# Attention A of a three-stage transformer kernel: scores on 32 rows of TensorE, the causal mask moved from TensorE to VectorE and GpSimd

## The edit

The queries and keys of the first pass lie in partitions 0 to 23 and those of the second in partitions 64 to 90, and each score matmul reads these rows alone, so that it uses one group of 32 rows of the array (row group 0 or 2). The stacks are no longer zeroed, but those of the second pass's keys are set to one, by VectorE. The mask matmuls go. In the first pass the last unit of each query tile, which holds the diagonal, has its maximum taken by one VectorE instruction that adds the triangle (behind zeros, in `upper`), writes the sum back to PSUM and accumulates the maximum; the other units keep the plain reduction. In the second pass the scores go unmasked to ScalarE, and GpSimd zeroes the lower triangle of the diagonal block of `pt` afterwards; the product of that tile waits for it.

```diff
--- before.py
+++ after.py
@@ -36,6 +36,7 @@
 A_D = 4
 A_ROWS = A_D * len(A_TERMS)
 A_K = A_ROWS + 3
+SIDE2 = 64
 LAG = 3
 RING1, RING2 = 3, 3
 TURN_OUT_AT, TURN_MAX_AT = 2, 6
...
@@ -296,6 +297,8 @@
             units1 = [(i, c, min(c + BANK, (i + 1) * P)) for i in range(NT) for c in range(0, (i + 1) * P, BANK)]
             units2 = [(i, max(i * P, c), c + BANK) for i in range(NT) for c in range(0, T, BANK) if c + BANK > i * P]
             n1, n2 = len(units1), len(units2)
+            first_unit = {i: n for n, (i, _, _) in reversed(list(enumerate(units2)))}
+            last_unit = {i: n for n, (i, _, _) in enumerate(units2)}
             pt_bufs = 4
             with ExitStack() as ctx:
                 def sem(name):
...
@@ -307,8 +310,7 @@
                 k2 = [sb(f"aa_k2_{i}", [P, T], BF16, ctx=ctx) for i in range(2)]
                 pt = [sb(f"aa_pt{i}", [P, T], ctx=ctx) for i in range(pt_bufs)]
                 vst = [sb(f"aa_vst{i}", [P, NT, 32], ctx=ctx) for i in range(2)]
-                masks = sb("aa_masks", [P, 2, P], ctx=ctx)
-                maskb = sb("aa_maskb", [P, 2, P], BF16, ctx=ctx)
+                upper = sb("aa_upper", [P, BANK], ctx=ctx)
                 identb = sb("aa_identb", [P, P], BF16, ctx=ctx)
                 pmax = sb("aa_pmax", [P, CH, NT], ctx=ctx)
                 negmax = sb("aa_negmax", [P, NT], ctx=ctx)
...
@@ -353,31 +355,29 @@
                 with nc.Block() as block:
                     @block.sync
                     def _(sp):
-                        sp.dma_start(masks[:], io["masks"].rearrange("m p n -> p m n")).then_inc(masks_in, 16)
-
                         sp.wait_ge(cleared, 1)
-
-                        def load(head, q, k, done):
+                        sp.dma_start(upper[:, BANK - P:], io["masks"][0]).then_inc(masks_in, 16)
+
+                        def load(head, q, k, row, done):
                             for side, dst in (("q", q), ("k", k)):
                                 src = parts_a[side][ds(head, 1)].rearrange("a e r t -> (a e r) t")
-                                sp.dma_start(dst[0:A_ROWS, :], src).then_inc(done, 16)
+                                sp.dma_start(dst[row:row + A_ROWS, :], src).then_inc(done, 16)
 
                         def load_max(head, par):
 
                             sp.wait_ge(m_row, head + 1)
-                            sp.dma_start(q2[par][A_ROWS:A_K, :].rearrange("a (t n) -> a t n", n=P), mrow[:]).then_inc(m_in, 16)
+                            sp.dma_start(q2[par][SIDE2 + A_ROWS:SIDE2 + A_K, :].rearrange("a (t n) -> a t n", n=P), mrow[:]).then_inc(m_in, 16)
 
                         for g in range(2):
-                            load(g, q1[g], k1[g], in1[g])
-
-                        sp.wait_ge(cleared2, 2)
+                            load(g, q1[g], k1[g], 0, in1[g])
+
                         for g in range(2):
-                            load(g, q2[g], k2[g], in2[g])
+                            load(g, q2[g], k2[g], SIDE2, in2[g])
                         load_max(0, 0)
                         for g in range(2):
 
                             sp.wait_ge(ready1, n1 * (g + 1))
-                            load(g + 2, q1[g], k1[g], in1[g])
+                            load(g + 2, q1[g], k1[g], 0, in1[g])
 
                         def step(s, par, half):
                             if has_head(s, 1):
...
@@ -385,11 +385,11 @@
                             if has_head(s, 4):
 
                                 sp.wait_ge(ready1, n1 * (s + 3))
-                                load(s + 4, q1[par], k1[par], in1[par])
+                                load(s + 4, q1[par], k1[par], 0, in1[par])
                             if has_head(s, 2):
 
                                 sp.wait_ge(ready2, n2 * (s + 1))
-                                load(s + 2, q2[par], k2[par], in2[par])
+                                load(s + 2, q2[par], k2[par], SIDE2, in2[par])
 
                         for k in range(0, H // 2 - 2):
                             step(k * 2, 0, k)
...
@@ -400,8 +400,9 @@
                     @block.vector
                     def _(dve):
                         link = Linked(dve, clear_steps)
-                        for stack in q1 + k1:
-                            nc.vector.memset(stack[:].bitcast(mybir.dt.uint32), 0)
+                        nc.vector.memset(upper[:], 0.0)
+                        for stack in k2:
+                            nc.vector.memset(stack[SIDE2:SIDE2 + A_K, :], 1.0)
                         for v in vst:
                             link(nc.vector.memset(v[:], 0.0))
                             nc.vector.memset(v[:, :, HD], 1.0)
...
@@ -409,9 +410,9 @@
                         nc.vector.memset(zeros[:], 0.0)
                         nc.vector.memset(rsum[:], 0.0).then_inc(cleared, 1)
 
+                        nc.vector.tensor_copy(identb[:], identf[:]).then_inc(consts, 1)
+
                         dve.wait_ge(masks_in, 16)
-                        nc.vector.tensor_copy(maskb[:], masks[:])
-                        nc.vector.tensor_copy(identb[:], identf[:]).then_inc(consts, 1)
 
                         def normalise(head):
 
...
@@ -427,8 +428,13 @@
                             for n, (i, c0, c1) in enumerate(units1):
 
                                 dve.wait_ge(ready1, head * n1 + (n + 1))
-                                nc.vector.tensor_reduce(pmax[:, c0 // BANK, i:i + 1], ps1[(head * n1 + n) % RING1][:, 0:c1 - c0], AX,
-                                                        ALU.max).then_inc(taken1, 1)
+                                scores, most = ps1[(head * n1 + n) % RING1][:, 0:c1 - c0], pmax[:, c0 // BANK, i:i + 1]
+                                if c1 == (i + 1) * P:
+                                    step = nc.vector.tensor_tensor_reduce(scores, scores, upper[:, BANK - (c1 - c0):],
+                                                                          1.0, 2 * MASKED, ALU.add, ALU.max, most)
+                                else:
+                                    step = nc.vector.tensor_reduce(most, scores, AX, ALU.max)
+                                step.then_inc(taken1, 1)
                                 if n == NORMALISE_AT and before is not None:
                                     normalise(before)
 
...
@@ -455,14 +461,15 @@
 
                     @block.gpsimd
                     def _(pool):
-                        for stack in q2 + k2:
-                            last = nc.gpsimd.memset(stack[:].bitcast(mybir.dt.uint32), 0)
-                        last.then_inc(cleared2, 1)
-
-                        pool.wait_ge(cleared2, 1)
-                        for stack in k2:
-                            last = nc.gpsimd.memset(stack[0:A_K, :], 1.0)
-                        last.then_inc(cleared2, 1)
+                        nothing = nc.gpsimd.to_reg(0.0)
+
+                        def mask_diagonal(head, i):
+                            unit = head * n2 + first_unit[i]
+
+                            pool.wait_ge(exped, unit + 1)
+                            block = pt[i % pt_bufs][:, i * P:(i + 1) * P]
+                            nc.gpsimd.affine_select(block, block, [[1, P]], ALU.is_ge, nothing, base=0,
+                                                    channel_multiplier=-1).then_inc(causal, 1)
 
                         pool.wait_ge(cleared, 1)
 
...
@@ -495,6 +502,8 @@
 
                                     nc.gpsimd.tensor_tensor(word[:], zeros[:, 0:1], zeros[:, 0:1], ALU.add)
                                 copy_values(s + 1, 1 - par)
+                            for i in range(NT):
+                                mask_diagonal(s, i)
                             if has_head(s, 2):
                                 split_max(s + 2)
 
...
@@ -540,14 +549,6 @@
                     def _(pe):
 
                         pe.wait_ge(consts, 1)
-                        last_unit = {i: n for n, (i, _, _) in enumerate(units2)}
-
-                        def masked(out, lhsT, rhs, mask):
-                            if mask is None:
-                                return nc.tensor.matmul(out, lhsT, rhs, start=True, stop=True)
-                            nc.tensor.matmul(out, lhsT, rhs, start=True, stop=False)
-                            cols, m = mask
-                            return nc.tensor.matmul(cols, identb[:], maskb[:, m, :], start=False, stop=True)
 
                         def scores1(head, par, n):
                             i, c0, c1 = units1[n]
...
@@ -555,9 +556,8 @@
                             if number >= RING1:
 
                                 pe.wait_ge(taken1, number - RING1 + 1)
-                            out = ps1[number % RING1][:, 0:c1 - c0]
-                            mask = (out[:, c1 - c0 - P:], 0) if c1 == (i + 1) * P else None
-                            masked(out, q1[par][:, i * P:(i + 1) * P], k1[par][:, c0:c1], mask).then_inc(ready1, 1)
```

(11 more changed lines are left out.)

## The program it belongs to

```python
def attn_a(x, wq, wk, wv, wo, head_dirs, scale):      # x: 2 x 2048 x 256, 16 heads
    q3 = (x @ wq).reshape(b, t, h, 3).transpose(0, 2, 1, 3)
    k3 = (x @ wk).reshape(b, t, h, 3).transpose(0, 2, 1, 3)
    v = (x @ wv).reshape(b, t, h, hd).transpose(0, 2, 1, 3)
    q_on_dir = jnp.einsum('bhtd,hd->bht', q3, head_dirs)
    k_on_dir = jnp.einsum('bhtd,hd->bht', k3, head_dirs)
    scores = jnp.einsum('bhtd,bhsd->bhts', q3, k3) * scale + q_on_dir[..., :, None] * k_on_dir[..., None, :]
    scores = jnp.where(jnp.tril(jnp.ones((t, t), dtype=bool)), scores, -jnp.inf)
    attn = jax.nn.softmax(scores, axis=-1)
    return jnp.einsum('bhts,bhsd->bhtd', attn, v).transpose(0, 2, 1, 3).reshape(b, t, c) @ wo

x = x + attn_a(layernorm(x), ...)
x = x + ffn(layernorm(x), ...)       # top-1 of 8 experts
x = x + attn_b(layernorm(x), ...)    # scores (1 + arccos(cosine)) ** -3.2, doubly normalised
x = x + ffn(layernorm(x), ...)
```

## Where the time went without the edit

| | |
|---|---|
| time, median of 3 runs | 3108.01 us (3103.37 to 3128.01) |
| profiled execution | 3107.56 us; span of its slowest core 3105.8 us |
| PE busy | 2269.7 us (73%), 10980 matmuls |
| DVE busy | 2532.6 us (82%), 3249 instructions |
| ACT busy | 2343.2 us (75%), 2086 instructions |
| POOL busy | 895.5 us (29%), 274 instructions |
| attention A, by its tiles | about 95 to 610 us of the span |

### Profiler output for the unedited kernel

One profiled execution on the slowest core, in us unless ns is written; L12 is line 12 of the kernel. 1 busy time (PEld: TensorE's weight loads), 2 busy tenths in 40 slices (PEclk: granted clock), 3 DMA queues, 4 the chain that ended last, 5 costly groups with the idle time before them and its releaser, 6 DMA issues. The chain is left out here.

```text
span 3105.8 us, 29959 instructions; the slowest of 8 cores (3075.8 to 3105.8 us)
## 1 busy us (share of the span) xinstructions
PE 2269.7 (73%) x10980; PEld 863.4 (28%) x10980; DVE 2532.6 (82%) x3249; ACT 2343.2 (75%) x2086; POOL 895.5 (29%) x274
## 2 busy tenths in 40 slices
PE   5699999889663686766866768667676676766856
PEld 3133333354340222222222222222222222222213
DVE  3778778255566999999999999999999999999943
ACT  1166666600024999999999999999999999999991
POOL 0100000000010072542724526336254372443600
PEclk8799999977775798988988889889898898888987
DMA  2100000000021000000000000000000000000001
GB/s 64 28 12 17 17 12 14 29 6 1 16 61 41 11 0 11 11 0 11 1 11 11 1 11 0 11 10 1 10 8 4 10 1 11 10 1 1 1 0 40
DMA packets 28242, 39.77 MB, mean 13 GB/s; under 512 B 5824, under 2 KB 23104, under 8 KB 28096
## 3 DMA queue, kind: packets, MB, share of 16 engines
q1 hardware_dynamic: 28096, 37.86, 4.4%
HBM read 27.68 MB, written 9.96 MB: 12 GB/s over the span
## 5 line engine op out<-in xcount | busy, mean ns | idle before, releaser
L1421 POOL TENSOR_TENSOR ab_f<-ab_f 128x3072 f32<-128x3072 f32 (+1 forms) x150 | 845.9, 5648 | 1155.7 <-DVE ab_neg L1345 1155.7
L1274 PE MATMUL ab_psX<-ab_f,ab_per_right 128*128 128x512 f32 x768 | 430.5, 643 | 325.8 <-ACT ab_f L1450 325.7
L1339 DVE TENSOR_SCALAR ab_f<-ab_psC 128x1024 f32<-128x1024 f32 (+1 forms) x614 | 597.9, 1035 | 49.3 <-PE ab_psC L1245 26.6
L1355 DVE TENSOR_TENSOR ab_f<-ab_psC,ab_f 128x1024 f32<-128x1024 f32 (+1 forms) x615 | 590.7, 1036 | 5.0 <-PE ab_psC L1249 3.3
L1245 PE MATMUL ab_psC<-ab_qs,ab_ks 97*128 97x512 bf16 (+1 forms) x1024 | 390.6, 419 | 167.4 <-DVE ab_f L1339 93.7
L1436 ACT ACTIVATE ab_f<-ab_f 128x4096 f32<-128x4096 f32 x128 | 454.8, 3608 | 53.0 <-POOL ab_f L1421 52.6
L1459 ACT ACTIVATE ab_f<-ab_f 128x2048 f32<-128x2048 f32 x256 | 492.0, 1922 | 1.0
L1245 PE MATMUL ab_psC<-X 97*128 97x512 bf16 (+1 forms) x1024 | 382.0, 408 | 119.6 <-DVE ab_f L1339 85.8
L1468 ACT ACTIVATE ab_f<-ab_f 128x4096 f32<-128x4096 f32 x128 | 450.7, 3603 | 1.0 <-DVE ab_f L1355 0.9
L430 DVE TENSOR_REDUCE aa_pmax<-aa_ps 128x1 f32<-128x512 f32 (+3 forms) x640 | 357.3, 606 | 92.2 <-PE aa_ps L550 56.4
L533 ACT ACTIVATE aa_pt<-aa_ps 128x512 f32<-128x512 f32 (+3 forms) x640 | 305.8, 548 | 147.2 <-PE aa_ps L550 142.6
(11 more groups left out here) (187 smaller groups left out, 2093.2 us busy)
## 6 DMA issues: line engine op xcount, KB each, us to landing
f_ew<-in_expert_w SPq DMA_DIRECT2D x4, 1024.0 KB
aa_q<-parts_a_q SPq DMA_DIRECT2D x32, 96.0 KB
aa_k<-parts_a_k SPq DMA_DIRECT2D x32, 96.0 KB
parts_b_q<-pb_part SPq DMA_DIRECT2D x24, 128.0 KB
parts_b_k<-pb_part SPq DMA_DIRECT2D x24, 128.0 KB
X<-in_x SPq DMA_DIRECT2D x4, 512.0 KB, 8.8
parts_a_q<-pa_part SPq DMA_DIRECT2D x24, 64.0 KB, 1.9
parts_a_k<-pa_part SPq DMA_DIRECT2D x24, 64.0 KB, 1.9
```

The source lines that it names most:

```text
L1274: nc.tensor.matmul(psX[k % 2][:], per_right[:], f[:, i, c:c + BANK], start=True, stop=False)
L1339: last = nc.vector.tensor_scalar(place_of(n)[:, a:b, :], cosine, CLIP, -CLIP, ALU.min, ALU.max)
L1355: last = nc.vector.tensor_tensor(place_of(n)[:, a:b, :], numerator, place_of(n)[:, a:b, :], ALU.mult)
L1421: nc.gpsimd.tensor_tensor(cols, cols, cols, ALU.mult).then_inc(squared, 1)
```

## Measured

The kernel now needs 3.7% more time.

The changed kernel takes 3224.32 us (median of 4 runs, 3223.7 to 3228.37) against 3118.01 us before (4 runs of each): a ratio of 1.0369, 95% interval 1.0334 to 1.0405. The ratio leaves out one run of before, 3169.4 us, that fell in a slower state of the chip, so it is not the quotient of the two medians (1.034). It is slower by 3.7%; 3083 us was predicted. The profiled execution has a span of 3226.6 us on its slowest core, core 2.

A forecast was written before the change was run, and what follows sets the result against it. TensorE bounds attention A at 29.9 us a head; afterwards VectorE paces it at 27.8. Saving 29 us over 14 heads and 2 in the last two, less 6 in the first two, takes 25 off 3108: 3083 us, range 3050 to 3118.

The forecast's parts named there:

- TensorE is the bound of attention A, and VectorE and ScalarE have room.: Attention A's middle 14 heads: TensorE busy 412.8 of 419 us, 29.9 us a head; VectorE 330.0, ScalarE 275.0.
- the 27.8 us a head: Middle 14 heads after the change: VectorE sets the pace, 26.8 us plus about 1 us waiting, against 29.9 before.
- The mask matmuls go, 1.9 us a head.: Attention A, TensorE: 32 mask matmuls a head go, each 0.06 us from start to start, 1.9 us a head.
- Neighbouring score matmuls of the two passes overlap.: Attention A, TensorE: score passes take about 15 us a head together; full overlap of neighbours removes about 7 us more.
- With the overlap TensorE needs some 21 us a head.: Attention A: without masks and with full overlap of score matmuls, TensorE needs some 21 us a head, against 29.9.
- Without any overlap TensorE would need 28.0 us: Attention A, fallback case: TensorE needs 28.0 us a head if no score matmuls overlap, nearly the same as 27.8.
- VectorE's new step costs 0.2 us more than a reduction.: Attention A, VectorE: each of 16 add-and-maximum steps a head costs an estimated 0.2 us extra, 3.2 us a head.
- The strongest way to the other side is a dear VectorE step, 3134 us.: Attention A: step costs 0.4 us extra, VectorE bounds at about 31 us a head; slower by over 1%: chance 0.14.

## Looking back

### Why the prediction was wrong

The main cause: with score matmuls that use 24 or 27 of the array's 128 rows, TensorE's granted clock fell to 1.2 GHz for nearly all of attention A (0.52 over its middle stretch, where the kernel before had 1.00), and everything else that TensorE does there took nearly twice as long. With the score matmuls put back on 128 rows (and the stacks zeroed for it), all other parts of the change left in, the clock was 0.97 over that stretch and a head took 29.7 us; with the change as it is, 39.0 us at 0.52; before, 30.3 us. Attention A grew by 151 us on the core that ended last.

Point by point:

- *TensorE is the bound of attention A, and VectorE and ScalarE have room.* Right, before and after. After the change TensorE was busy for 537 of 545 us in the middle stretch, and VectorE and ScalarE waited for it; so VectorE never came to set the pace, at the 27.8 us a head that the forecast of 3083 us rests on.
- *The mask matmuls go, 1.9 us a head.* The mechanism was right and the size too large. With the masks moved and the scores on all 128 rows, a head took 28.84 us at full clock, against 29.95 before: 1.1 us, net of what the moved steps add.
- *Neighbouring score matmuls of the two passes overlap.* Right: they start in pairs at the same instant (316.58 us both, 317.01 us both). With both passes on the same row group, where they can't, a head took 50.8 us instead of 39.0 at nearly the same low clock (0.50 and 0.52), so the overlap is worth 11 to 12 us there. The Trainium skill, "TensorE: Matmul & The Clock Gate", Part 3 (packing small matmuls), describes this overlap of tiles, and the trace agrees for two.
- *With the overlap TensorE needs some 21 us a head.* This is the step that failed. It took the price of 512 columns, 0.22 us, from the kernel before, and with it the full clock at which it was measured, and held that clock through a change of what TensorE runs. At the clock that was granted a pair takes 0.43 us: the overlap gained exactly what the clock lost, so the scores took about the 15 us that they had taken. The rest of TensorE's head before, 29.9 less 15 less 1.9 us of masks, is some 13 us of products and turns (transposes by matmul), and those nearly doubled (eight products: 1.87 us to the next matmul for 1.00). 15 and 24 are 39 us, and 39.0 were measured. *"Without any overlap TensorE would need 28.0 us"* fell in the same way: without overlap it needed 50.8 on few rows, at half the clock, and 28.8 on 128 rows, at full clock.
- *VectorE's new step costs 0.2 us more than a reduction.* Mis-sized. The read of the accumulator takes 0.142 us by itself, but the next step starts with it: on 512 columns the new step took 0.60 us from its start to the next step's, as a reduction does. From one head's maxima to the next, in the first two heads, where VectorE runs nearly without a gap, it was 22.06 us instead of 21.66 (22.24 with the scores on 128 rows), at most 0.04 us for each of 16 steps; not all of that need be the step's, since with plain reductions and 32-row scores it was 22.16. VectorE was not the bound.
- *The strongest way to the other side is a dear VectorE step, 3134 us.* The wrong rival. The clock stood in the rows of before: 1.00 in the stretches where score matmuls on 128 rows ran without a gap, 0.75 in the first two heads where TensorE waits for VectorE. The stretch at 0.75 shows that the clock can fall, the price could be estimated from the rows (every time of TensorE up to twice as long), and this way was not weighed at all.

Which other cause could it have been? Four were tried. *TensorE has less to do without the masks*: with the masks gone and 128 rows the clock was 0.97. *The steps on VectorE and GpSimd hold up the heads*: they were there in the same run, with attention A ending at 601 us. *The overlap of two matmuls*: with two 64-row matmuls side by side, also in pairs, it was 0.89, and with 24 and 27 rows and no overlap 0.50. *The slow start*, since the first two heads ran at 0.50 after the change and at 0.75 before: with 64 rows the first two heads ran at 0.50 too, and with 128 rows at 0.55, and the clock rose afterwards. The 32-row score matmuls alone, put into the kernel before, gave 0.50 and 3422 us.

The last two heads have one score pass only, so no overlap, and give the same order: 0.50 with 27 rows, 0.74 with 64, 1.00 with 128. The Trainium skill, "TensorE: Matmul & The Clock Gate", Part 1, says that the clock gate goes by how busy TensorE has been. By the profile's busy time TensorE was as busy after as before (537 of 545 us, 413 of 419) and got half the clock, so that busy time alone does not tell the grant: the rows in use count in some form. In what form the chip counts them, no run here shows.

Of the 151 us, 121 show in the span of the slowest core, and that is because two different cores are compared. The slowest core before, core 7, spent 358 us at a clock of 0.74 between the end of attention A and the first cosine, and the slowest core after, core 2, 329 us at 0.81. Core 2 took 330 us at 0.82 for it before, so the change gave nothing back in that stage, and its own span grew by 150.5 us. Why core 7 was granted less there in the execution before was not tried.

### What to carry to other kernels

A time of TensorE read from a trace holds only for the clock at which it was taken. Before a change makes matmuls use fewer rows of the array, price the stage a second time with all of TensorE's times at half the clock, and ask which matmuls it does not touch would pay for it. Look at the granted clock of the changed stretch first: untouched matmuls that take nearly twice as long (here 1.87 us for 1.00) say at once that it is the clock and not the new code. Where two small matmuls can sit side by side, halves of the array filled up with zero rows kept most of the clock (0.89) and the overlap, at 26.9 us a head against 39.0; that kernel took 3085.9 us, in one run, beside 3114.5 us (3089.2 to 3128.0) for the kernel before.

### What the runs showed of the hardware

- TensorE busy for 537 of 545 us was granted 0.52 of its clock with 24 and 27 rows in use, 0.89 with 64 and 64 in the same pairs (busy for 357 of 376 us), and 0.97 (1.00 once risen) with 128 (405 of 414). Rows that hold only zeros counted: the 128-row stacks hold 24 or 27 rows of data and zeros in the others.
- Two score matmuls in row groups 0 and 2 ran fully side by side: 0.43 us for both at 1.2 GHz, what one takes there alone.
- A 128-row matmul between 32-row ones cost 0.38 to 0.40 us a time at that clock, in part because it keeps them from overlapping.
- A custom VectorE instruction that adds, writes back and accumulates a maximum took 0.60 us to the next step's start on 512 columns, as a plain reduction did; its accumulator read (142 ns) ran beside the next step.
